# A graph layer's sort block: row mean and variance on ScalarE, weight loads and degree keys moved into it

## What was changed

The six weight loads are issued by the sort block, behind the load of `x`. GpSimd clears `zeros` and `kv_bd` and folds the identity into `wkg` there. ScalarE sums the rows of each tile with an accumulated copy: 24 tiles between the two copies of turned keys of round 17, 25 behind the second, and then the squares of the rows less their mean, 49 tiles. The first block finds sum of squares in `var`; its `bn_stats` loop and the steps that combine its results are gone. The six VectorE steps that make the degree keys move from behind the sort to the beginning of rounds 9, 10 and 11, with `more_cols` as their scratch.

```diff
 # sort_block, sync
-                sp.dma_start(rows_a[:, 0:NT - 1, :], ...).then_inc(stored, 16)
-                sp.dma_start(rows_a[0:TAIL, NT - 1, :], xin[(NT - 1) * P:N, :]).then_inc(stored, 16)
+                sp.dma_start(rows_a[0:TAIL, NT - 1, :], xin[(NT - 1) * P:N, :]).then_inc(x_in, 16)
+                sp.dma_start(rows_a[:, 0:NT - 1, :], ...).then_inc(x_in, 16)
+                for half, d in ((wkg[:, :, 0:C], v["wk"]), (wkg[:, :, C:2 * C], v["gnn_w"][0]), ...):
+                    sp.dma_start(half, d.rearrange("(k p) n -> p k n", p=P)).then_inc(wts_in, 16)
...
+                sp.wait_ge(wts_in, 16 * 6)
 # sort_block, gpsimd
                 pool.memset(rows_a[:, NT - 1, :], 0.0).then_inc(filled, 1)
+                pool.memset(zeros[:, :], 0.0).then_inc(folded, 1)
+                pool.memset(kv_bd[:, :, :], 0.0).then_inc(folded, 1)
+                pool.wait_ge(wts_in, 16 * 6)
+                for k in range(CK):
+                    r = slice(C + k * P, C + (k + 1) * P)
+                    pool.tensor_tensor(wkg[:, k, r], wkg[:, k, r], ident[:, :], ALU.add).then_inc(folded, 1)
+                pool.wait_ge(folded, 2 + CK)
 # sort_block, scalar
+                SOON = 24
+                def add_rows(a, z):
+                    for t in range(a, z):
+                        if t >= 4:
+                            act.wait_ge(summed, t - 3)
+                        act.activation(junk[:, t % 4, :], rows_a[:, t, :], ACT.Copy, accum_out=var[:, t:t + 1]).then_inc(summed, 1)
...
+                        if (k, side_) == (LEVELS, 0):
+                            act.wait_ge(x_in, 32)
+                            add_rows(0, SOON)
...
+                add_rows(SOON, NT)
+                act.wait_ge(summed, NT)
+                act.activation(mean[:, :], var[:, :], ACT.Copy, scale=1.0 / C).then_inc(summed, 1)
+                act.activation(minus[:, :], var[:, :], ACT.Copy, scale=-1.0 / C).then_inc(summed, 1)
+                act.wait_ge(summed, NT + 2)
+                for t in range(NT):
+                    if t >= 4:
+                        act.wait_ge(summed, NT + 2 + t - 3)
+                    act.activation(junk[:, t % 4, :], rows_a[:, t, :], ACT.Square, bias=minus[:, t:t + 1], accum_out=var[:, t:t + 1]).then_inc(summed, 1)
+                act.wait_ge(summed, 2 * NT + 2)
 # sort_block, vector
+                edge = more_cols[e, 0:EC].bitcast(I32)
+                def edge_keys_of(k):
+                    if k == 9:
+                        s(dve.tensor_scalar(edge, src_i[e, :], 7, None, ALU.logical_shift_right))
+                        s(dve.tensor_copy(tile_e[e, :], edge))
+                    if k == 10: ...  # self_e, two steps
+                    if k == 11: ...  # loc_e, two steps
                 for k in range(8, LEVELS + 1):
...
+                    edge_keys_of(k)
...
-                s(dve.tensor_scalar(edge_a[e, :], src_i[e, :], 7, None, ALU.logical_shift_right))
-                s(dve.tensor_copy(tile_e[e, :], edge_a[e, :]))
-                ...  # four more: loc_e and self_e
 # first_block, sync: the six loads of weights are gone
 # first_block, vector
-                s(dve.memset(zeros[:, :], 0.0))
-                s(dve.memset(kv_bd[:, :, :], 0.0))
-                with dve.Fori(0, NT) as t:
-                    dve.bn_stats(stats[:, ds(t, 1), :].rearrange("p a n -> p (a n)"), flat_a(t)).then_inc(S["stat"], 1)
-                dve.wait_ge(S["stat"], NT)
-                norm_stats(dve, s, stats, mean[:, :], var[:, :], rstd[:, :], S["var_ready"], S["var_rooted"])
-                dve.wait_ge(S["wts_in"], 16 * 6)
-                for k in range(CK):
-                    ...  # add the identity to wkg
+                s(dve.tensor_scalar(var[:, :], var[:, :], 1.0 / C, LN_EPS, ALU.mult, ALU.add))
+                dve.sem_inc(S["var_ready"], 1)
+                dve.wait_ge(S["var_rooted"], 1)
+                s(dve.reciprocal(rstd[:, :], var[:, :]))
                 dve.sem_inc(S["fold"], 1)
```

More of the change, by code:

```diff
@@ L159, in build @@
                 block_src = sb("block_src", [P, NT * KP], BF16)
+                zeros = sb("zeros", [P, P])
+                wkg, wv3, w12 = (sb(n, [P, CK, 2 * C]) for n in ("wkg", "wv3", "w12"))
                 sort_block(nc, outer, alloc, locals())
@@ L246, in sort_block @@
         chunk_id, chunk_off, chunk_loc = carve(4 * P).bitcast(I32), carve(4 * P), carve(4 * P).bitcast(I32)
-        edge_a, edge_b = carve(EC).bitcast(I32), carve(EC).bitcast(I32)
-        edge_c = carve(EC)
         assert room[0] <= NT * C
@@ L258, in sort_block @@
         win = [sem(f"s_win{i}") for i in range(5)]
-        lists_made = sem("s_lists_made")
+        lists_made, x_in, wts_in, summed, folded = (sem("s_" + n) for n in "lists_made x_in wts_in summed folded".split())
+        junk = sb("junk", [P, 4, C])
+        minus = sb("minus", [P, NT])
+        zeros, wkg, wv3, w12, kv_bd, mean, var = (v[n] for n in ("zeros", "wkg", "wv3", "w12", "kv_bd", "mean", "var"))
         win_turned = sem("s_win_turned")
@@ L278, in _ @@
                 xin = v["x"]
-                sp.dma_start(rows_a[:, 0:NT - 1, :], xin[0:(NT - 1) * P, :].rearrange("(t p) c -> p t c", p=P)).then_inc(stored, 16)
-                sp.dma_start(rows_a[0:TAIL, NT - 1, :], xin[(NT - 1) * P:N, :]).then_inc(stored, 16)
-                n += 2
+                sp.dma_start(rows_a[0:TAIL, NT - 1, :], xin[(NT - 1) * P:N, :]).then_inc(x_in, 16)
+                sp.dma_start(rows_a[:, 0:NT - 1, :], xin[0:(NT - 1) * P, :].rearrange("(t p) c -> p t c", p=P)).then_inc(x_in, 16)
+                for half, d in ((wkg[:, :, 0:C], v["wk"]), (wkg[:, :, C:2 * C], v["gnn_w"][0]), (wv3[:, :, 0:C], v["wv"]),
+                                (wv3[:, :, C:2 * C], v["gnn_w"][3]), (w12[:, :, 0:C], v["gnn_w"][1]), (w12[:, :, C:2 * C], v["gnn_w"][2])):
+                    sp.dma_start(half, d.rearrange("(k p) n -> p k n", p=P)).then_inc(wts_in, 16)
                 last = keys[of[LEVELS][3]]
@@ L513, in _ @@
                 assert at == of[7][3]
+                edge = more_cols[e, 0:EC].bitcast(I32)
[3 more added lines that the diff above has]
+                        s(dve.tensor_copy(tile_e[e, :], edge))
+                    if k == 10:
+                        s(dve.tensor_tensor(loc_e[e, :], src_i[e, :], dst_i[e, :], ALU.not_equal))
+                        s(dve.scalar_tensor_tensor(self_e[e, :], loc_e[e, :], 128.0, edge, ALU.mult, ALU.add))
+                    if k == 11:
+                        s(dve.tensor_scalar(edge, src_i[e, :], P - 1, None, ALU.bitwise_and))
+                        s(dve.tensor_copy(loc_e[e, :], edge))
                 for k in range(8, LEVELS + 1):
@@ L787, in first_block @@
         made = sb("made", [P, 2, KD * P], BF16)
[L788 to L791, removed]
+        zeros, wkg, wv3, w12 = (v[n] for n in ("zeros", "wkg", "wv3", "w12"))
         t_row = sb("t_row", [P, 2, C])
@@ L816, in _ @@
             def _(sp):
[L817 to L824, removed]
                 def store_xt(t, h):
@@ L889, in _ @@
                 s = Chain(dve, S["dsteps"]).step
-                s(dve.memset(zeros[:, :], 0.0))
-                s(dve.memset(kv_bd[:, :, :], 0.0))
-                with dve.Fori(0, NT) as t:
-                    dve.bn_stats(stats[:, ds(t, 1), :].rearrange("p a n -> p (a n)"), flat_a(t)).then_inc(S["stat"], 1)
-                dve.wait_ge(S["stat"], NT)
-                norm_stats(dve, s, stats, mean[:, :], var[:, :], rstd[:, :], S["var_ready"], S["var_rooted"])
-                dve.wait_ge(S["wts_in"], 16 * 6)
-                for k in range(CK):
-                    r = slice(C + k * P, C + (k + 1) * P)
-                    s(dve.tensor_tensor(wkg[:, k, r], wkg[:, k, r], ident[:, :], ALU.add))
+                s(dve.tensor_scalar(var[:, :], var[:, :], 1.0 / C, LN_EPS, ALU.mult, ALU.add))
+                dve.sem_inc(S["var_ready"], 1)
+                dve.wait_ge(S["var_rooted"], 1)
+                s(dve.reciprocal(rstd[:, :], var[:, :]))
                 dve.sem_inc(S["fold"], 1)
```

## What the kernel has to compute

```python
def _layernorm(x, axis=-1, eps=1e-05):
    m = jnp.mean(x, axis=axis, keepdims=True)
    v = jnp.var(x, axis=axis, keepdims=True)
    return (x - m) / jnp.sqrt(v + eps)
...
xn = _layernorm(x, axis=-1)
x = x + _L0_gnn_ref(xn, edge_index, L0_gnn_weight, L0_gnn_bias) + _L0_mix_ref(xn[None], ...)[0]
x = x + _L0_ffn_ref(_layernorm(x, axis=-1)[None], ...)[0]
```

## Where the time went without the edit

| | |
|---|---|
| time, median of 3 runs | 3553.05 us (3552.24 to 3555.16) |
| the profiled execution's own time | 3558.19 us |
| its span | 3556.5 us |
| PE, DVE, ACT, POOL busy | 87%, 48%, 23%, 51% of the span |
| sort block | from the start to about 290 us of the span |
| bn_stats of the first block | 291.46 to 315.49 us |
| first matrix product of the first block | 318.87 us |

### One profiled run, no edit

One profiled execution on the slowest core, in us unless ns is written; L12 is line 12 of the kernel. 1 busy time (PEld: TensorE's weight loads), 2 busy tenths in 40 slices (PEclk: granted clock), 3 DMA queues, 4 the chain that ended last, 5 costly groups with the idle time before them and its releaser, 6 DMA issues. The chain is left out here.

```text
span 3556.5 us, 64639 instructions
## 1 busy us (share of the span) xinstructions
PE 3108.5 (87%) x22225; PEld 2674.2 (75%) x22225; DVE 1694.7 (48%) x3465; ACT 819.4 (23%) x2114; POOL 1797.5 (51%) x1760
## 2 busy tenths in 40 slices
PE   1834999949999999699999996999999994799985
PEld 1732555528999998588898885899999983699974
DVE  7887777764444444422222223344433336344546
ACT  4302555551000000200011002111111115233332
POOL 1001000007777777467777775566666653455550
PEclk9999999979999999899999998999999997999997
DMA  0022333345655565455555554455555542743336
GB/s 11 1 82 79 141 142 138 138 171 177 189 188 188 187 192 188 128 174 176 180 175 174 178 176 144 143 160 159 161 159 161 159 132 73 256 109 107 108 93 218
DMA packets 270234, 526.01 MB, mean 148 GB/s; under 512 B 45482, under 2 KB 172734, under 8 KB 270100
## 3 DMA queue, kind: packets, MB, share of 16 engines
q1 hardware_dynamic: 173220, 288.17, 23.8%
q0 software_dynamic: 81472, 222.21, 20.3%
q10 hardware_dynamic: 15408, 14.03, 1.9%
HBM read 407.87 MB, written 116.37 MB: 147 GB/s over the span
## 5 line engine op out<-in xcount | busy, mean ns | idle before, releaser
L1261 POOL DMA_INDIRECT prod_rows<-u_rows,cols x1470 | 1496.8, 1018 | 1144.8 <-issue 968.9
L1579 PE MATMUL bank<-prod_parts,prod_adj 128*128 128x256 bf16 x9261 | 1064.1, 273 | 4.4 <-DMA prod_adj<-adjacency 4.3
L1579 PEld LDWEIGHTS bank<-prod_parts,prod_adj 128*128 128x128 bf16 x9261 | 908.9, 98 | 118.9 <-DMA prod_adj<-adjacency 5.1
L1588 PE MATMUL bank<-prod_rows,prod_hot 128*128 128x256 f32 x2940 | 658.8, 379 | 0.0
L1588 PEld LDWEIGHTS bank<-prod_rows,prod_hot 128*128 128x128 f32 x2940 | 551.0, 190 | 71.4
L1482 DVE SCALAR_TENSOR_TENSOR rows_a<-bank,back,prod_term 128x256 f32 (+1 forms) x98 | 47.4, 484 | 543.6 <-PE bank L1588 543.6
L1482 DVE SCALAR_TENSOR_TENSOR rows_b<-bank,back,prod_term 128x256 f32 (+1 forms) x49 | 23.7, 484 | 523.2 <-PE bank L1588 523.2
L1381 DVE TENSOR_TENSOR prod_hot<-locs,iota 128x1280 f32<-128x1280 f32 (+1 forms) x147 | 218.8, 1488 | 10.4 <-issue 5.6
L2087 PEld LDWEIGHTS bank<-expert_col,expert_w_tile 128*128 128x128 f32 x1696 | 199.7, 194 | 7.6 <-issue 5.1
L2087 PE MATMUL bank<-expert_col,expert_w_tile 128*128 128x128 f32 x1696 | 200.9, 277 | 3.1 <-DVE expert_w_tile L2041 1.9
L2096 PE MATMUL bank<-expert_w,expert_hid_t 128*128 x848 | 200.8, 380 | 1.3 <-ACT expert_hid_t L2023 1.3
(11 more groups left out here) (399 smaller groups left out, 3897.3 us busy)
## 6 DMA issues: line engine op xcount, KB each, us to landing
prod_adj<-adjacency SPq DMA_DIRECT2D x147, 672.0 KB, 4.0
adjacency<-first_made SPq DMA_DIRECT2D x49, 672.0 KB, 3.0
prod_rows<-u_rows,cols POOLq DMA_INDIRECT x1470
expert_w<-in_L_ffn_w SPq DMA_DIRECT2D x32, 512.0 KB, 6.9
expert_b<-in_L_ffn_b ACTq DMA_DIRECT2D x106, 128.0 KB
term_rows<-first_t_term SPq DMA_DIRECT2D x49, 256.0 KB, 2.0
prod_t_col<-xt_rows SPq DMA_DIRECT2D x98, 128.0 KB, 2.7
prod_term<-term_rows SPq DMA_DIRECT2D x98, 128.0 KB
```

Of the source, the lines that this page charges most:

```text
L1261: pool.indirect_dma_start(rows[:, t % 2, i, :], None, u_d[k], bass.IndirectOffsetOnAxis(ap=cols[:, t * WIN + i:t * WIN + i + 1], axis=0)). ...
L1579: ins = pe.matmul(bank[6 + h][:, 0:C], adj[:, h, j * P:(j + 1) * P], parts_[:, j, m, :], start=j == 0 and m == 0, stop=False)
L1588: ins = pe.matmul(bank[6 + h][:, 0:C], hot[:, i, :], rows[:, h, i, :], start=False, stop=i == WIN - 1)
```

## Forecast, written ahead of the run

VectorE's row statistics were taken to bound the stretch between the sort block and the first matrix product. The time before, less 26 us, plus about 1 us lost on ScalarE, gave 3528 us, range 3524 to 3537.

## On the chip

The edit saved 0.65% of the run time.

The change makes the kernel faster: 3529.09 us median of 3 runs (3528.35 to 3533.41) against 3553.05 us. The ratio is 0.9935 with an interval of 0.9912 to 0.9957, which is 15 to 31 us of 3553; the medians differ by 24.0 us. The profiled execution has a span of 3527.4 us and a time of 3529.09 us.

What follows compares the result with a forecast made beforehand.

Steps and rivals of the forecast that it cites:

- What is left in the first block: First block's start: ScalarE's table load (1.28 us), a root, reciprocal (0.47 us), handshakes (estimated 0.5 us); TensorE starts about 2.3 us in.
- ScalarE's time: Sort block: 24 sums have 16 us between copies; 25 sums and 49 squares behind have some 46 us, 0.62 us each.
- a row of ACTIVATEs of the same size: Profile row used to price sums and squares on ScalarE: 24.2 us for 49, 0.49 us each.
- the accumulated sum: Addition to each ScalarE ACTIVATE in the sort block, shown by no row: estimated 0.1 to 0.2 us each.
- The 74 behind the last keys: 25 sums and 49 squares on ScalarE behind the second copy of round 17, predicted to end between 288 and 295 us.
- the folds on GpSimd: Folds moved to GpSimd, idle in the sort block: claimed to be worth nothing.
- nothing but the row statistics: Between sort block's end and first matrix product: claimed nothing else runs; bn_stats takes 24.03 us, TensorE idle 35.36 us.
- The total of 26 us: First block: TensorE would start about 2.3 us behind the block's start, not 28.4, 26 us less.
- The degree keys: Sort block: keys move from VectorE's wait for gathers to its wait for copies; counted as nothing.
- a loss of 1 us on ScalarE: Sort block's end: likeliest loss about 1 us of the 26, with ScalarE's last 74 ending between 288 and 295 us.

## Afterwards

### Why the prediction was right, and where some of its terms were off

**The cause.** Before, TensorE stood for 28.4 us behind the barrier that ends the sort, while VectorE ran bn_stats (24.03 us), the steps that combine it and the fold, and six weight loads came in beside it. The change computes the statistics on ScalarE ahead of that barrier, where ScalarE had 46 us without work, and the first matrix product starts 2.15 us behind the block's start. It starts at 293.03 us, not 318.87; the 25.84 us are the gain, and the median fell by 24.0 us, from 3553.05 to 3529.09. With the statistics alone moved, and weights and fold left in the first block, the product started at 297.84 and the kernel took 3536.23 us; with weights, clears, fold and degree keys moved and bn_stats left, 317.56 and 3554.77 us, no gain to be measured. So the statistics are the main cause, 21.0 of 25.84 us; the remaining 4.8 us come only with weights, clears and fold moved too.

**It is the place that pays.** The same sums run behind the barrier took 44.3 us in a row, more than the bn_stats they replace, and the kernel took 3572.32 us, slower than before. Here work that nearly doubled was free where its engine would have waited, and dear where all others waited for it.

**What is left in the first block.** The prediction put the table load, root, reciprocal and handshakes at 2.3 us; 2.15 us were measured. This sum held.

**ScalarE's time was over-estimated.** The prediction took 0.49 us from a row of ACTIVATEs of the same size, added an estimated 0.1 to 0.2 us for the accumulated sum, let the last sum end between 288 and 295 us and took off 1 us for it. That step failed: the last sum ended at 279.67 us, 11.2 us ahead of the block, and nothing was lost. The 74 behind the last keys took 34.7 us (244.95 to 279.67), where the prediction allowed 44 to 51. The row that it went by is of an ACTIVATE with a scale and a bias from memory, 588 ns long; the sums have neither and took 404 ns, the squares a bias only, 493 ns. In the Trainium skill, the page "ScalarE: Activation LUTs", section "What ACT_TABLE_LOAD costs", gives 186 ns and 0.833 ns per element for an ACTIVATE with a constant scale and bias and about 93 ns more for each of the two that comes from memory, by which an estimate for 256 elements is 399 and 492 ns; the trace agrees, with 404 and 493. The read of the accumulator is an instruction of its own, 0.19 us long, but it mostly overlaps its neighbours. The ACTIVATEs of the earlier row, 588 ns long and without such a read, start 0.49 us apart, 0.10 less than their length; the sums and squares, 404 and 493 ns long, start 0.40 and 0.49 us apart, their full length. If all of them would overlap alike without the read, it costs an estimated 0.1 us each, the low end of what the prediction allowed. The term that was mis-sized is then the 0.49 us that it was added to: by the same estimate 0.3 us for the sums and 0.4 us for the squares. No run leaves the read out, so this split stays an estimate; the total is measured.

**The weights were not priced.** The prediction counted only what was left in the first block and called the folds on GpSimd worth nothing; it said that nothing but the row statistics ran between the barrier and the first product, though six weight loads ran there too. But with bn_stats gone and weights, clears and fold back in the block, VectorE waited 5.37 us for the last load and the product started 4.81 us later. The total of 26 us held only since the change moves them as well; a reader who took the statistics alone for the whole gain would have expected 5 us too much.

**The degree keys** were counted as nothing, and with them back behind the sort the product started at 293.28 us against 293.03, 0.57 us later when both are counted from the end of ScalarE's wait for the load of the edges. So, by one trace of each, moving them was worth about half a us, not nothing, and far less than the 4.7 us that the six steps take. In the trace of the change VectorE waits only 0.26 us for ScalarE behind the first two and the last two of the six steps, where it waited 1.29 us before: they fit, closely.

**Some of the closeness is luck.** The forecast of 3528 us is the time before, less 26 us, plus a loss of 1 us on ScalarE that did not occur. The median, 3529.09 us, came within 1.1 us of it, but the three runs of the changed kernel lie 5 us apart, from 3528.35 to 3533.41 us.

### What to carry to other kernels

When one engine alone works behind a barrier, look for an engine that idles ahead of the barrier and has the data already; count whether the work fits into its idle time there, not whether it is quicker at it. Then ask what the removed work had covered (here six loads that took 8 us from the block's start to the first product), and move that too, or a fifth of the gain stays behind. For an effect below the scatter of a long untouched stage (here 6.6 us), take the start of the first dependent instruction from the trace rather than the end time.

### What the runs showed of the hardware that was not expected

GpSimd's fold in the sort, two additions of 128x128 from 226.10 us on, slowed VectorE's tiny steps beside it. The timeline before, two steps:

```profile
225.66 0.17 DVE L458 TENSOR_SCALAR sort_size<-sort_off 128x11 f32<-128x11 f32 x1
225.87 0.23 DVE L459 SCALAR_TENSOR_TENSOR sort_off<-sort_size,sort_one,sort_off 128x11 f32<-128x11 f32 x1
```

The same two steps and the fold in the change:

```profile
226.16 0.42 DVE L492 TENSOR_SCALAR sort_size<-sort_off 128x11 f32<-128x11 f32 x1
226.62 0.37 DVE L493 SCALAR_TENSOR_TENSOR sort_off<-sort_size,sort_one,sort_off 128x11 f32<-128x11 f32 x1
...
226.10 0.86 POOL L353 TENSOR_TENSOR wkg<-wkg,ident 128x128 f32<-128x128 f32 x2 [27.19 <-DMA w<-in_L_gnn_weight]
```

They took 0.42 and 0.37 us instead of 0.17 and 0.23, so the fold costs the sort 0.39 us there; with weights and fold back in the first block they took 0.17 and 0.23 us again. In the three other runs with the fold in the sort they took 0.21 to 0.34 and 0.37 to 0.38 us, a cost of 0.18 to 0.31 us. The other way round, which had been expected, with the degree keys back behind the sort the first two of GpSimd's gathers took 1.74 and 1.10 us beside VectorE's steps; with the keys between the rounds they took 1.18 and 0.95 us. In the kernel before, where the steps ran there too, the first and the third took 1.30 and 1.68 us. In the Trainium skill, the page "SBUF — State Buffer", section "SBUF: two separate sides", says that VectorE and GpSimd share one pair of ports as an exclusive lock, and that a DMA issued by GpSimd is held up while VectorE runs certain operations that take it; these rows agree with it in kind, and no run here separates that lock from another cause.
